# Turned items of the second pass spread from its 6th to its 98th item, and the first layer's weights split early on ScalarE and VectorE

**Profiler page.** How to read it: one execution, slowest core, us unless ns; L and a number is a source line. 1 busy time by engine, 2 the same in 40 slices (tenths; PEclk the granted TensorE clock), 3 DMA queues, 4 the chain that set the end, 5 groups by cost and what they waited for, 6 DMA issues and landing times.

```text
span 339.6 us, 8253 instructions
## 1 busy us (share of the span) xinstructions
PE 308.9 (91%) x2828; PEld 197.6 (58%) x2828; DVE 242.3 (71%) x225; ACT 207.0 (61%) x1574; POOL 163.4 (48%) x173
## 2 busy tenths in 40 slices
PE   0149779989999999999999999999999999999997
PEld 0025445646666666665766666665665656577874
DVE  0014446978898899899867879889889988984010
ACT  1000001997998998998411069989999999950011
POOL 5777777777777777777737774000303202000000
PEclk9999999999999999999999999999999999999999
DMA  6512422434344344345324345404236311000000
GB/s 205 225 27 67 116 86 91 154 112 130 91 149 130 117 148 150 88 138 166 94 74 153 91 146 175 156 27 161 90 122 210 106 61 42 2 2 0 0 2 0
DMA packets 14616, 34.83 MB, mean 103 GB/s; under 512 B 4720, under 2 KB 4976, under 8 KB 14576
## 3 DMA queue, kind: packets, MB, share of 16 engines
q1 hardware_dynamic: 8880, 26.96, 23.2%
q0 software_dynamic: 5696, 7.35, 9.2%
HBM read 34.29 MB, written 0.00 MB: 101 GB/s over the span
## 4 chain that ended last, share of the span: by engine, by line
PE 81%; issue 1%; DVE 1%; ACT 1%; DVEq 0%
PE psum L440 38%; PE psum L465 19%; PE psum L452 12%; PE psum L420 3%; PE psum L516 2%; PE psum L508 2%; PE psum L510 2%; PE psum L509 2%; ACT b_prod L343 1%; DVE b_prod L385 1%; PE psum L523 1%; DVE prod L374 1%; PE psum L480 0%; ACT e_pairs L331 0%; DVE z_hi L390 0%
## 5 line engine op out<-in xcount | busy, mean ns | idle before, releaser
L374 DVE TENSOR_TENSOR prod<-psum,e_pairs 128x1024 f32<-128x1024 f32 x152 | 179.6, 1218 | 64.5 <-PE psum L440 64.1
L343 ACT ACTIVATE b_prod<-b_prod 128x64 f32<-128x64 f32 x768 | 184.0, 242 | 16.0 <-DVE b_prod L385 15.5
L440 PE MATMUL psum<-e_pairs,weights 64*128 64x256 f32 x1216 | 155.0, 392 | 6.2 <-ACT e_pairs L331 3.2
L440 PEld LDWEIGHTS psum<-e_pairs,weights 64*128 64x128 f32 x1216 | 116.1, 190 | 51.6 <-issue 37.6
L343 ACT ACTIVATION_READ_ACCUMULATOR b_prod<-b_prod 128x1 f32 x768 | 144.4, 188 | 0.0
L311 POOL DMA_INDIRECT gathered<-in_tbl,ids_sb x128 | 120.8, 944 | 43.1 <-issue 38.4
L465 PE MATMUL psum<-prod,sel_sb 128*32 128x256 f32 x1216 | 77.5, 385 | 4.3 <-DVE prod L374 4.3
L331 ACT COPY e_pairs<-psum 128x256 f32<-128x256 f32 (+1 forms) x27 | 12.7, 470 | 80.5 <-PE psum L420 80.5
L385 DVE TENSOR_TENSOR b_prod<-psum,kept 128x1024 f32<-128x1024 f32 x48 | 58.4, 1216 | 4.3 <-PE psum L452 4.3
L465 PEld LDWEIGHTS psum<-prod,sel_sb 128*32 128x32 f32 x1216 | 34.0, 110 | 44.3 <-DVE prod L374 21.9
L452 PE MATMUL psum<-weights,e_pairs 64*128 64x512 f32 x192 | 50.8, 604 | 0.0
(11 more groups left out here) (26 smaller groups left out, 63.7 us busy)
## 6 DMA issues: line engine op xcount, KB each, us to landing
weights<-in_chunks SPq DMA_DIRECT2D x50, 512.0 KB, 3.3
gathered<-in_tbl,ids_sb POOLq DMA_INDIRECT x128, 2.7
w_raw<-in_w POOLq DMA_DIRECT2D x4, 512.0 KB, 4.6
kept<-in_tbl,ids_sb POOLq DMA_INDIRECT x32, 2.6
w_sb<-in_w SPq DMA_DIRECT2D x1, 512.0 KB, 3.9
ids_sb<-in_idx SPq DMA_DIRECT2D x1, 80.0 KB, 1.9
ident_sb<-in_ident SPq DMA_DIRECT2D x1, 64.0 KB, 2.2
z_cols<-in_dense SPq DMA_DIRECT2D x1, 32.0 KB, 4.1
```

What stands on the lines that cost most here:

```text
L343: last = nc.scalar.activation(part, part, ACT.Copy, accum_out=z_cols[:, bt, col + x:col + x + 1])
L374: nc.vector.tensor_tensor(prod[:, f % PROD_RING].rearrange("q o j b -> q j o b"), u, e, ALU.mult)\
L440: last = nc.tensor.matmul(psum[:, item_bank(n) + o, HALF * j:HALF * (j + 1)], weights[rows, ring, at + P * j:at + P * (j + 1)], e_pairs[ro ...
```

**Starting point.**

| what | before |
|---|---|
| median of 3 runs | 340.85 us (340.8 to 341.27) |
| the profiled execution, its time | 341.4 us |
| its span in the trace | 339.6 us |
| TensorE busy | 308.9 us, 91% |
| VectorE busy | 242.3 us, 71% |
| ScalarE busy | 207.0 us, 61% |
| GpSimd busy | 163.4 us, 48% |
| moved by DMA | 34.83 MB, mean 103 GB/s |

**Reference program.**

```python
e = jnp.stack([tbl_k[ids[:, k]] for k in range(40)], axis=1)      # 512 x 40 x 64
z = jnp.einsum('bie,fie,bif->bi', e[:, rowidx], param, e[:, colidx])   # 512 x 780, param 64 x 780 x 64
h = jnp.concatenate([z, dense_ctx], axis=1)                       # 512 x 796
h = jnp.maximum(h @ W_top1 + b_top1, 0.0)                         # 512 x 512
h = jnp.maximum(h @ W_top2 + b_top2, 0.0)                         # 512 x 256
y = h @ W_top3                                                    # 512 x 1
```

**Modification.** The lists are made for each pass on its own. In the second pass turned items may come from its 6th to its 98th item, and a turned item may be up to two couples ahead of the paired ones; the first pass keeps its order of items. The first layer's weights are loaded behind the first chunk of pair weights, into the room of `b_prod`; all four parts are split before the first item, the high part by ScalarE and the low part by VectorE. The second layer's weights are loaded in the second pass, into a part of `e_pairs` that the first pass has left. Steps C wait for their own turned items, sessions end where a block of sums ends, and the first layer takes its blocks in another order. The code is renamed in places; cut to its core:

```diff
-FIRST_B, LAST_B = 14, 94
-
-
-def items_of_a_pass():
+B_RANGES = [(14, 94), (6, 98)]
+
+
+def even(at, taken, total, first, last):
+    return taken < total and (last - first) * taken <= total * (at - first)
...
-    total, items = len(f) + len(b), []
-    for i in range(total):
-        come = max([max(max(s[:2]) for s in x[1]) for x in items if x[0] == "F"], default=0)
-        taken = sum(x[0] == "B" for x in items)
-        due = taken < len(b) and (LAST_B - FIRST_B) * taken <= len(b) * (i - FIRST_B) and b[taken][1][0] <= come
-        items.append(b[taken] if due else f.pop(0))
+    total, items, come, bs = len(f) + len(b), [], 0, 0
+    for at in range(total):
+        if even(at, bs, len(b), *B_RANGES[p]) and b[bs][1][0] <= come + 2 * p:
+            items.append(b[bs])
+            bs += 1
+        else:
+            items.append(f.pop(0))
+        come = max(come, last_couple(items[-1]))
     return items
 
 
-PASS = items_of_a_pass()
-ITEMS = len(PASS)
-ALL_ITEMS = PASSES * ITEMS
-F_ITEMS = [i for i, x in enumerate(PASS) if x[0] == "F"]
-B_ITEMS = [i for i, x in enumerate(PASS) if x[0] == "B"]
-NF, NB = len(F_ITEMS), len(B_ITEMS)
+def last_couple(item):
+    return max(max(s[:2]) for s in item[1]) if item[0] == "F" else item[1][0]
+
+
+LISTS = [items_of_a_pass(p) for p in range(PASSES)]
+ITEMS = len(LISTS[0])
+ALL = LISTS[0] + LISTS[1]
+ALL_ITEMS = len(ALL)
+
+OF = {k: [n for n in range(ALL_ITEMS) if ALL[n][0] == k] for k in "FB"}
...
-W1_AT = 150
...
+def block_ends(n):
+    at = OF["F"].index(n) % NF
+    return at % Z_WINDOWS == Z_WINDOWS - 1 or at == NF - 1
...
+def session(at):
+
+    for size in range(1, min(4, len(SUMS) - at) + 1):
+        if block_ends(SUMS[at + size - 1]):
+            return size
+    return 3
 
 
 def group_at(n):
-    return GROUP_OF[COUPLES * (n // ITEMS) + last_couple(n % ITEMS)]
+    first = ITEMS * (n // ITEMS)
+    return GROUP_OF[COUPLES * (n // ITEMS) + max(last_couple(ALL[x]) for x in range(first, n + 1))]
...
+TURNS = [[n for n in OF["B"] if B_GROUPS.index(ALL[n][1][:2]) <= 8 * x + 7][-1] for x in range(ZC)]
...
-    steps, groups, sums, late, turned = [], 0, [], [], 0
+
+    steps, groups, taken, done, late, turned = [("W", c) for c in range(W1_CHUNKS)], 0, 0, 0, [], 0
     for n in range(ALL_ITEMS):
-        if n >= W1_AT and n % 10 == 0 and (n - W1_AT) // 10 < W1_CHUNKS:
-            steps.append(("W", (n - W1_AT) // 10))
-        while groups < len(GROUPS) and group_at(n + 1 if STARVED <= groups < EARLY_GROUPS else n) >= groups:
+        while groups < len(GROUPS) and group_at(min(n + 1, ALL_ITEMS - 1) if STARVED <= groups < EARLY_GROUPS else n) >= groups:
             if groups < STARVED:
-                steps += [("S", x) for x in sums]
-                sums = []
+                steps += [("S", x) for x in SUMS[done:taken]]
+                done = taken
             steps.append(("T", groups))
             groups += 1
         steps.append(("M", n))
-        (sums if kind(n) == "F" else late).append(n)
+        taken += kind(n) == "F"
+        if kind(n) == "B":
+            late.append(n)
         while late and n >= late[0] + SUM_BEHIND:
             steps.append(("R", late.pop(0)))
-        size = session(sums[0]) if sums else 1
-        if len(sums) >= size and n >= sums[size - 1] + BEHIND:
-            steps += [("S", x) for x in sums[:size]]
-            sums = sums[size:]
+        size = session(done) if done < taken else 1
+        if taken - done >= size and n >= SUMS[done + size - 1] + BEHIND:
+            steps += [("S", x) for x in SUMS[done:done + size]]
+            done += size
             if EARLY_GROUPS <= groups < len(GROUPS) and group_at(min(n + LEAD, ALL_ITEMS - 1)) >= groups:
                 steps.append(("T", groups))
                 groups += 1
-            elif groups == len(GROUPS) and turned < ZC - 1:
+            elif groups == len(GROUPS) and turned < len(TURNS) and n >= TURNS[turned] + 8:
                 steps.append(("C", turned))
                 turned += 1
-    return steps + [("R", x) for x in late] + [("S", x) for x in sums] + [("C", x) for x in range(turned, ZC)]
+    steps += [("R", x) for x in late] + [("S", x) for x in SUMS[done:taken]]
+    return steps + [("C", x) for x in range(turned, len(TURNS))]
...
+        w1_raw = b_prod[:].rearrange("p x o j f -> p x (o j f)")
+        w2_sb = e_pairs[:, 8:8 + H1 // P, batch_half(0)]
...
+                    for x in range(W1_CHUNKS):
+                        sp.dma_start(w1_raw[:, x, :], w1[:, x, :]).then_inc(w1_in[x], 16)
...
-                    sp.dma_start(w2_sb[:], w2).then_inc(mlp_in, 16)
...
+                if c == CHUNKS[0] + WEIGHT_RING:
+                    sp.wait_ge(u_done, ITEMS)
+                    sp.wait_ge(prod_done, ITEMS)
+                    sp.dma_start(w2_sb, w2).then_inc(mlp_in, 16)
...
-            for c in range(2):
-                pool.dma_start(w1_raw[:, c, :], w1[:, c, :]).then_inc(w1_in[c], 16)
-            for c in range(W1_CHUNKS):
-                pool.wait_ge(w1_hi_done, c + 1)
-                nc.gpsimd.tensor_tensor(w1_lo[:, c, :], w1_raw[:, c % 2, :], w1_hi[:, c, :].bitcast(f32), ALU.subtract)\
-                  .then_inc(w1_lo_done, 1)
-                if c + 2 < W1_CHUNKS:
-                    pool.wait_ge(w1_lo_done, c + 1)
-                    pool.dma_start(w1_raw[:, c % 2, :], w1[:, c + 2, :]).then_inc(w1_in[c % 2], 16)
...
                 elif what == "W":
-                    act.wait_ge(w1_in[n % 2], 16 * (n // 2 + 1))
-                    nc.scalar.copy(w1_hi[:, n, :], w1_raw[:, n % 2, :]).then_inc(w1_hi_done, 1)
+                    act.wait_ge(w1_in[n], 16)
+                    nc.scalar.copy(w1_hi[:, n, :], w1_raw[:, n, :]).then_inc(w1_hi_done, 1)
...
+                elif what == "W":
+                    dve.wait_ge(w1_hi_done, n + 1)
+                    nc.vector.tensor_tensor(w1_lo[:, n, :], w1_raw[:, n, :], w1_hi[:, n, :].bitcast(f32), ALU.subtract)\
+                      .then_inc(w1_lo_done, 1)
...
-            order = [*range(ZF, ZB), *range(ZF)]
+            order = [ZF, *range(ZF - 1), *range(ZF + 1, ZB), ZF - 1]
```

More of the change, by code:

```diff
@@ L28, with items_of_a_pass @@
 ROW_COUPLES = 4
-FIRST_B, LAST_B = 14, 94
-def items_of_a_pass():
+B_RANGES = [(14, 94), (6, 98)]
+def even(at, taken, total, first, last):
+    return taken < total and (last - first) * taken <= total * (at - first)
+def items_of_a_pass(p):
     f = []
@@ L42, in items_of_a_pass, with places @@
     b = [("B", (c, m, i)) for c, m in B_GROUPS for i in range(PASS_BT)]
-    total, items = len(f) + len(b), []
-    for i in range(total):
-        come = max([max(max(s[:2]) for s in x[1]) for x in items if x[0] == "F"], default=0)
-        taken = sum(x[0] == "B" for x in items)
-        due = taken < len(b) and (LAST_B - FIRST_B) * taken <= len(b) * (i - FIRST_B) and b[taken][1][0] <= come
-        items.append(b[taken] if due else f.pop(0))
-    return items
-PASS = items_of_a_pass()
-ITEMS = len(PASS)
-ALL_ITEMS = PASSES * ITEMS
-F_ITEMS = [i for i, x in enumerate(PASS) if x[0] == "F"]
-B_ITEMS = [i for i, x in enumerate(PASS) if x[0] == "B"]
-NF, NB = len(F_ITEMS), len(B_ITEMS)
+    total, items, come, bs = len(f) + len(b), [], 0, 0
[6 more added lines that the diff above has]
+        come = max(come, last_couple(items[-1]))
+    return items
+def last_couple(item):
[5 more added lines that the diff above has]
+OF = {k: [n for n in range(ALL_ITEMS) if ALL[n][0] == k] for k in "FB"}
+SUMS = OF["F"]
+NF = len(OF["F"]) // PASSES
 CHUNK = 8
[L59 to L65, removed]
+def places(items):
+    place, groups, fill, holes = [], {}, 0, []
+    for kind, x in items:
         size = 2 if kind == "F" else 4
@@ L68, in places @@
             place.append(groups[x[:2]])
-        elif kind == "F" and hole is not None:
-            place.append(hole)
-            hole = None
+        elif size == 2 and holes:
+            place.append(holes.pop(0))
         else:
             if fill % CHUNK + size > CHUNK:
-                hole = fill
+                holes.append(fill)
                 fill += 2
@@ L79, in places, with chunk_of @@
                 groups[x[:2]] = place[-1]
[L80 to L90, removed]
+    assert not holes
+    return place, -(-fill // CHUNK)
+PLACE, CHUNKS = zip(*(places(x) for x in LISTS))
+ALL_CHUNKS = sum(CHUNKS)
+def chunk_of(n):
+    p = n // ITEMS
+    return sum(CHUNKS[:p]) + PLACE[p][n % ITEMS] // CHUNK
+FIRST_USE = [min(n for n in range(ALL_ITEMS) if chunk_of(n) == c) for c in range(ALL_CHUNKS)]
+LAST_USE = [max(n for n in range(ALL_ITEMS) if chunk_of(n) == c) for c in range(ALL_CHUNKS)]
 Z_WINDOWS = 16
+ZF = -(-NF // Z_WINDOWS)
 DENSE_COL = 16 * len(B_GROUPS)
@@ L99, in pair_index, with z_row @@
     return i * (2 * FIELDS - i - 1) // 2 + j - i - 1
-def z_row(t, half):
-    return P * (t // 64) + 32 * (t % 4) + 2 * ((t % 64) // 4) + half
+def z_row(window, j, o, half):
+    return 32 * (2 * j + o) + 2 * window + half
 Z_BANK, E_BANK = 6, 7
```

(151 more changed lines are left out.)

**Forecast.** TensorE was taken to set the pace from about 40 us to the second pass's end. Winning back 2, perhaps 2.5 us of waits, against 0 to 0.5 us for the early split, gave 338.8 us, between 336.8 and 341.0.

**Outcome.** Change in run time: +1.2%.

The changed kernel takes 345.15 us (344.37 to 345.56, 4 runs) against 340.83 us for the kernel before in the same call: a ratio of 1.012, 95% interval 1.010 to 1.0141. The change makes the kernel slower by 4.3 us, where 2 us less had been forecast. The profiled execution took 345.33 us, with a span of 343.5 us. In the later call that the experiments come from, 6 of 24 executions of the kernel before took 342.4 to 342.5 us at a mean granted clock of 0.995, where the other 18 took 340.3 to 341.6; none of the six was traced, so their cause is open.

A forecast was written before the change was run, and what follows sets the result against it.

The forecast's parts named there:

- a late end of the last turned sum: At the last turn: the last turned sum, four items later, holds that turn; 1 us in the slower case of 342.5 us.
- the turned sums get more room: On ScalarE in the second pass: its turned sums, 3.9 us each, have more room once turned items are spread; no gain priced.
- hidden waits of TensorE on VectorE: Between 180 and 300 us: VectorE holds TensorE back, some 3.5 us in all; the change gives back 2, perhaps 2.5 us.
- The gap of 0.72 us: Between 180 and 300 us: one TensorE gap, counted among the some 3.5 us of waits that come from VectorE.
- the pieces of 0.25 us: Between 180 and 300 us: about eleven TensorE pieces of 1.09 and 1.14 us where 0.86 was enough, 0.25 us each.
- a round of 4.3 items: Second pass, while 24 turned items lie in 80: some 5.35 us on TensorE, 5.4 to 5.5 on VectorE, holding TensorE back.
- The early weight split: Ahead of the first item: four ScalarE copies and 2 MB of loads moved there; costs nothing or up to 0.5 us.
- the third couple's rows: At the start: these gathered rows, at 19.4 us, start the first item; added loads are done by about 16 us.

**Why the prediction was wrong.**

**The main cause.** The changed list of steps puts two turned sums of 3.9 us each on ScalarE between the copy of the last group's rows and the copy of the first turned block, where the kernel before had one, and the second of the two is ready late. The copy waits behind them until 282.0 us, though its block was turned by 279.5. VectorE, whose list has the matching subtraction at that place, stands still for 3.03 us (0.56 before), TensorE for 2.28 us behind it, and TensorE comes back at half its clock. With that one copy moved ahead of the second sum on ScalarE, and nothing else touched, the kernel took 340.75 us instead of 345.15. The reverse, the copy moved behind a sum in the kernel before, took 347.54 us instead of 340.91. Both directions were measured, so this is shown and not only argued.

**The bill.** Of the 4.1 us that the stretch costs, 2.3 us are the idle time. The other 1.8 us is the clock: TensorE ran at 2.4 GHz, stood idle for 2.28 us, and its granted clock was then 0.51, that is 1.2 GHz, between 284.6 and 288.1 us:

```profile
282.00:284.60 2.60, 0.32 (x6) 0.12 (x3) 2.06 (x3) 0.51 (x2) 0.00 (x0) 1.00 0.00 0
284.60:288.10 3.50, 3.50 (x25) 1.89 (x28) 3.16 (x3) 2.57 (x22) 0.00 (x0) 0.51 0.02 5
288.10:292.00 3.90, 3.90 (x40) 2.72 (x32) 2.18 (x2) 1.36 (x12) 0.00 (x0) 1.00 0.00 0
```

These are windows of the changed kernel (length, then busy us and instructions by engine, granted clock, DMA share, GB/s). One paired item's products took 1.98 us there where they took about 0.9 at the same place in the kernel with the copy moved, and three sums 2.22 instead of 1.43. By the Trainium skill, "TensorE: Matmul & The Clock Gate", Part 1, the gate knows two states, half of the pulses and all of them. The trace agrees: around the gap its stretches are at 0.51 and at 1.00.

**The step that failed.** The prediction, 338.8 us, put the wait for the first turned block's copy at nothing. It named a late end of the last turned sum as the danger, but for the second turn alone, at the end, and there nothing was lost: from that turn to the end both kernels take 30.5 us. It took ScalarE's load as an average, by which the turned sums get more room: from 20.0 down to 15.1 us busy of 20 is what happened, and it did not prevent the wait. The price was set by which sums stand ahead of one short copy in ScalarE's own order and when each can start, and for that the list of steps had to be written out around the first turn. Written out, it shows that the spread alone moves these steps: turned items 171 and 174 become 172 and 175, so that the sum of 172 falls behind the last group's copy, and the turn comes behind item 177 instead of 178. The new rule that a turn waits for eight items after its block's last turned item does not come into it, since that item is the 164th. With less work on ScalarE the wait still grew, because the subtraction on VectorE has a fixed place in the list too.

**The spread of the turned items: the direction right, the size too large and half of it from elsewhere.** Forecast were 2 to 2.5 us from hidden waits of TensorE on VectorE. With the late split and the copy moved, the rest of the change takes 339.3 us against 340.91, a gain of 1.6 us. Some 0.8 us of that comes also without the spread: most of it is a wait of 0.72 us for a group's copy, which goes because the transposes are scheduled three to five items earlier. The spread adds about 0.8 us: with it and the copy moved the kernel took 340.75 us, without it 341.52. The new place of the second layer's load, the ends of sessions and the order of the first layer's blocks were not run alone, so what each is worth is not shown. The gap of 0.72 us was on the prediction's list, but it was put down to VectorE like the pieces of 0.25 us, of which the 0.8 us is the worth of about three. The forecast's price for VectorE was too high as well: it took 1.22 us and a gap for every item, so 5.4 to 5.5 us for a round of 4.3 items. In the kernel before two paired items in a row take 2.35 us together, so the second starts 1.13 us behind the first:

```profile
223.15 2.35 DVE L374 TENSOR_TENSOR prod<-psum,e_pairs 128x1024 f32<-128x1024 f32 x2
```

By that, 4.3 items cost VectorE some 4.9 us, against 5.35 for the same round on TensorE; this is an estimate, without VectorE's short work where a block of sums ends. In the trace of the kernel before VectorE stood idle for 13.9 of the 120 us from 180 to 300. So its load does not hold TensorE back in each round, as the forecast had it, and spreading the items had less to win. Which of the 0.25 us pieces went was not counted.

**The early weight split: forecast at 0 to 0.5 us, measured at 1.4 us.** The kernel with it took 340.75 us and without it 339.3. That the third couple's rows start the first item was right; that the added loads would be over in time to leave them alone was not. The first three transposes on TensorE, in the kernel before and then in the changed one:

```profile
12.34 0.66 PE L420 MATMUL psum<-ident_sb,kept 128*128 128x128 f32 x2 [12.34 <-DMA kept<-in_tbl,ids_sb]
...
19.42 0.66 PE L420 MATMUL psum<-ident_sb,kept 128*128 128x128 f32 x2 [3.95 <-DMA kept<-in_tbl,ids_sb]
```

```profile
13.20 0.66 PE L453 MATMUL psum<-ident_sb,kept 128*128 128x128 f32 x2 [13.20 <-DMA kept<-in_tbl,ids_sb]
17.48 0.66 PE L453 MATMUL psum<-ident_sb,kept 128*128 128x128 f32 x2 [3.62 <-DMA kept<-in_tbl,ids_sb]
21.39 0.66 PE L453 MATMUL psum<-ident_sb,kept 128*128 128x128 f32 x2 [3.25 <-DMA kept<-in_tbl,ids_sb]
```

The third couple comes 1.97 us later. The loads of 512 KB were in flight until about 18 us, not 16, and the gathers with them: one of the third couple's issues on GpSimd took 1.61 us instead of 0.94, so that its last gather was issued at 17.74 us and not 16.90, and between 3 and 20 us the median from issue to landing of a gather rose from 3.1 to 5.5 us. By the Trainium skill, "DMA: Bandwidth & Descriptors", "Queues, rings and completion order", an engine takes turns between its queues, a whole packet from one before it goes to the next. The landing times of 3.1 and 5.5 us agree with bulk loads and gathers sharing the engines so; no run here separates this from other reasons. The weight copies on ScalarE did hold its first copy of rows (it starts at 15.27 us, not 13.03), but the third couple's rows came later still, so that cost nothing. Of the 1.97 us, 1.40 were left from 34 us on and all through the first pass. The other 0.6 came back at the first 24 products, which took 4.72 us instead of 5.49, as more of them ran at the faster pace that TensorE reaches there in both kernels. By single traces the start of the second pass lies at 167.13, 166.44 and 166.24 us in three kernels with the early split and at 165.73, 165.07 and 165.14 in three without: 1.3 us apart by the means, near the 1.45 of the times. That the late copies and GpSimd's subtractions had cost anything in the second pass shows nowhere: the kernel that had them late was the fastest of all.

**The sum.** 1.4 us for the start, less 1.6 for the second pass, and 4.1 to 4.4 for the gap makes 3.9 to 4.2 us of the 4.3 measured. With 4.4 for the gap the sum closes by construction, since its terms are differences of the same medians; the 4.1 us, read from the traces, is the check that stands by itself.

**What to carry to other kernels.**

When a change moves items in lists that several engines follow in order, write out the new list around each rare step with a hand-over between engines, and read for each engine what stands before it and when that can start: a copy of 0.58 us behind two sums of 3.9 us cost seven times its own length here, in a stretch where its engine had become less busy. Price an idle gap of TensorE with the slow matmuls behind it; here they nearly doubled it. Loads that are put "early, where everything is idle" meet the first gathers, and a delay of the first item in a kernel that TensorE bounds to the end is paid for the most part: 1.4 of 1.97 us here.

**What the runs showed of the hardware.**

Not forecast was what follows a single idle gap of TensorE in work at full clock: behind one of 2.28 us the granted clock was 0.51 for 3.5 us, behind one of 3.99 us it was 0.50 for 5.9 us. Also new was that with four more transfers of 512 KB in flight even the issue of an indirect gather on GpSimd can take longer: 1.61 us for one, where most take 0.94. In the two other traces with the early loads the slowest of the third couple's issues took 1.14 and 1.21 us; in the three traces without them all of that couple's took 0.94. And the clock column cannot be trusted at the start: before 30 us the kernel before takes 2.08 us for 8 paired products, as behind the long gap (2.08 at 0.50), but the column reads 1.00 there.
